# Constant matmuls and the order of the first loads in a six-layer attention kernel

**Profiler page.** The page is one execution under the profiler, slowest core; times in us unless marked ns, Lnnn a source line. Parts: engine busy times, 40 slices in busy tenths (PEclk is TensorE's granted clock), DMA queues, the critical chain, the costliest instruction groups (busy, mean ns, idle before and its releaser), DMA issues.

```text
span 274.7 us, 7631 instructions; the slowest of 8 cores (272.3 to 274.7 us)
## 1 busy us (share of the span) xinstructions
PE 255.2 (93%) x2626; PEld 176.1 (64%) x2626; DVE 232.1 (84%) x585; ACT 192.5 (70%) x354; POOL 162.9 (59%) x182
## 2 busy tenths in 40 slices
PE   7969799999999999999999999999999999998685
PEld 7626477567667567567567577577577577567564
DVE  5498998898899899899899899899899899797624
ACT  6566568767768768768768768768768767677532
POOL 6469656368368468468468468468468467358000
PEclk9998999999999999999999999999999999999999
DMA  6932552712741731742722642722732722402300
GB/s 147 305 118 54 132 166 61 212 57 48 172 130 33 185 118 31 168 149 47 189 99 51 154 145 52 189 90 58 161 130 58 200 75 58 98 4 64 75 10 10
DMA packets 18038, 29.56 MB, mean 108 GB/s; under 512 B 3024, under 2 KB 5328, under 8 KB 18000
## 3 DMA queue, kind: packets, MB, share of 16 engines
q1 hardware_dynamic: 17712, 28.95, 39.5%
q10 hardware_dynamic: 288, 0.13, 0.2%
HBM read 17.14 MB, written 0.13 MB: 63 GB/s over the span
## 4 chain that ended last, share of the span: by engine, by line
PE 58%; DVE 12%; issue 6%; ACT 5%; POOL 3%; ACTq 0%; DVEq 0%; POOLq 0%
PE proj L1324 21%; PE turn L1310 12%; PE mix L1403 8%; PE ffn L1425 7%; PE score L1371 4%; PE score L1358 2%; ACT gate L636 2%; DVE gate L951 2%; POOL rcos L436 1%; DVE hT L977 1%; POOL qkr L443 1%; DVE root L816 1%; DVE peak L879 1%; PE stats L1434 1%; ACT L630 1%
## 5 line engine op out<-in xcount | busy, mean ns | idle before, releaser
L1324 PE MATMUL proj<-wqkv,x_attn 128*128 128x512 f32 x144 | 79.6, 639 | 3.3 <-ACT sq L560 1.3
L436 POOL TENSOR_TENSOR rcos<-rcos,rsin 128x512 f32<-128x512 f32 x24 | 30.5, 1271 | 28.3 <-DVE rsin L857 21.3
L452 POOL TENSOR_TENSOR rsin<-q_raw,tables 128x512 f32<-128x512 f32 x24 | 30.5, 1271 | 25.4 <-ACT q_raw L567 25.4
L459 POOL TENSOR_TENSOR rcos<-rcos,rsin 128x512 f32<-128x512 f32 x24 | 30.5, 1272 | 14.3 <-DVE root_h L820 11.3
L848 DVE TENSOR_TENSOR rcos<-proj,tables 128x512 f32<-128x512 f32 x48 | 33.0, 688 | 6.0 <-ACT sq L560 3.0
L560 ACT ACTIVATE sq<-proj 128x512 f32<-128x512 f32 x48 | 28.0, 598 | 11.7 <-PE proj L1324 7.2
L1324 PEld LDWEIGHTS proj<-wqkv,x_attn 128*128 128x128 f32 x144 | 22.8, 197 | 14.8 <-issue 10.5
L1310 PE MATMUL turn<-ident,qkr 128*128 128x128 f32 x192 | 30.5, 282 | 1.5 <-ACT qT L599 0.4
L1403 PEld LDWEIGHTS mix<-v,pT 128*32 128x32 f32 x768 | 19.8, 109 | 18.6 <-issue 9.4
L834 DVE TENSOR_REDUCE ssum<-sq 128x16 f32<-128x1024 f32 x24 | 29.2, 1217 | 3.0 <-ACT sq L560 2.7
L466 POOL TENSOR_TENSOR qkr<-rcos,rnorm 128x512 f32<-128x512 f32 x24 | 25.0, 1043 | 10.5 <-issue 8.4
(11 more groups left out here) (118 smaller groups left out, 479.4 us busy)
## 6 DMA issues: line engine op xcount, KB each, us to landing
wqkv<-in_Wqkv_dram SPq DMA_DIRECT2D x36, 256.0 KB, 4.6
v<-vn SPq DMA_DIRECT2D x72, 128.0 KB, 2.4
wo<-in_Wo_dram SPq DMA_DIRECT2D x12, 256.0 KB, 4.6
v<-vn SPq DMA_DIRECT2D x36, 64.0 KB, 2.0
w<-in_W_dram SPq DMA_DIRECT2D x6, 342.0 KB, 4.5
w<-in_W_dram SPq DMA_DIRECT2D x6, 192.0 KB, 4.5
rotary<-in_rotary_dram SPq DMA_DIRECT2D x2, 160.0 KB, 6.0
rotary<-in_rotary_dram SPq DMA_DIRECT2D x2, 128.0 KB, 5.0
```

The source lines that it names most:

```text
L436: nc.gpsimd.tensor_tensor(rcos[:, h, K], rcos[:, h, K], rsin[:, h, K], ALU.add).then_inc(k_added[h], 1)
L452: nc.gpsimd.tensor_tensor(halves(rsin[:, h, Q]), halves(q_raw[:, h])[:, :, ::-1, :], rotary_table(u, Q, 1), ALU.mult).then_inc(q_rotated_s ...
L459: nc.gpsimd.tensor_tensor(rcos[:, h, Q], rcos[:, h, Q], rsin[:, h, Q], ALU.add).then_inc(q_added[h], 1)
L1324: nc.tensor.matmul(proj_bank[h if i == V else i][:, :], x_attn[:, tokens(u)], wqkv[:, layer(u) % 2, h, i], start=True, stop=True).then_inc ...
```

**Starting point.**

| what | us |
|---|---|
| time, median of 3 runs | 277.31 |
| lowest and highest run | 276.36, 277.7 |
| span in the profile, slowest core (7) | 274.7 |
| span in the profile, shortest core (4) | 272.3 |
| TensorE busy, core 7 | 255.2 |

**Computes.**

```python
x = L0_attn_x                      # (8, 256, 128), one sequence per core
xn = layernorm(x)
# first attention: 16 blocks of 16 tokens, q/k/v with biases, softmax
# the six layers: windowed attention (16 heads of 64, windows of 32, rotary), then a gated feed-forward
for i in range(6):
    y = attn_layer(shift_tokens(y), Wqkv[i], ...) + y
    y = ffn_layer(shift_tokens(y), ...) + y
out = x + first_attention(xn) + y  # y starts as xn
```

**Patch.** The load of the first attention's weights (`wT`) is issued before the loads of the second half's key and query weights, the windows' load after them. TensorE gets more constant matmuls up to the first value projection, and one of 512 columns becomes two of 128.

```diff
--- before.py
+++ after.py
@@ -341,10 +341,10 @@
             for i in (K, Q):
                 load_first(0, i)
                 sp.dma_start(rotary[:, i, 0:ANGLES + DIM_HEAD], rotary_d[:, i, 0:ANGLES + DIM_HEAD]).then_inc(loaded_rotary[i], 16)
+            sp.dma_start(wT[:, :, :], wqkvT_d).then_inc(loaded_first, 16)
             load_first(1, K)
             load_first(1, Q)
             sp.dma_start(windows[:, :, :], windows_d).then_inc(loaded_windows, 16)
-            sp.dma_start(wT[:, :, :], wqkvT_d).then_inc(loaded_first, 16)
             sp.dma_start(vectors[:, :], vectors_d).then_inc(loaded_vectors, 16)
             load_first(0, V)
             load_first(1, V)
@@ -1515,32 +1515,34 @@
                                      mean[:, 0:1].broadcast_to([P, columns]), start=True, stop=True)
 
             pe.wait_ge(mean_set, 1)
-            keep_busy(5, P)
+            keep_busy(7, P)
             pe.wait_ge(loaded_x, 16)
             pe.wait_ge(loaded_centring, 16)
             for t in range(TILES):
                 nc.tensor.matmul(first_bank[t][:, 0:P], centring[:, :], acc[:, tokens(t)],
                                  start=True, stop=True).then_inc(centred0, 1)
-            keep_busy(1, P)
             for t in range(TILES):
+                keep_busy(1, P)
                 pe.wait_ge(sq0_ready, t + 1)
                 nc.tensor.matmul(first_var[t][:, 0:2], sq0[:, tokens(t)], mean[:, :], start=True, stop=True).then_inc(var0_done, 1)
-            keep_busy(1, P)
+            keep_busy(3, P)
             pe.wait_ge(loaded_ident, 16)
             for t in range(TILES):
                 pe.wait_ge(rstd0_ready, t + 1)
                 pe.wait_ge(xc0_ready, t + 1)
                 nc.tensor.matmul(first_bank[t][:, 0:P], rstd0[:, t:t + 1].broadcast_to([P, P]), ident[:, :],
                                  start=True, stop=True).then_inc(rstd0_spread, 1)
-            keep_busy(1, P)
+            keep_busy(3, P)
 
             project(0, 0, K, (-1, 0, K))
             project(0, 0, Q, (-1, 0, K))
             first_project()
-            keep_busy(1, HALF)
+            keep_busy(2, P)
             project(0, 1, K, (0, 0, K))
             project(0, 1, Q, (0, 0, Q))
+            keep_busy(1, HALF)
             project(0, 0, V, (0, 1, K))
+            keep_busy(1, 2 * P)
             project(1, 0, K, (0, 0, V))
             turn_keys(0, 0, (-1, 0, K))
             project(0, 1, V, (0, 1, Q))
```

**Effect.** The edit saved 1.1% of the run time.

The changed kernel takes 274.02 us (median of 4 runs, 273.13 to 274.97); the kernel before takes 276.9 us over its 4 runs (276.36 to 277.7). The ratio is 0.9892, 95% interval 0.9863 to 0.9921, so 1.1% faster. The profiled execution took 273.13 us and has a span of 271.2 us on its slowest core.

A forecast was written before the change was run, and what follows sets the result against it. TensorE's serial chain in each core's first 22 us, held back by its rate and a weight load, was taken to bound it; slowest core 274.7 to 272.9 us, 1.8 us cut to 1.4 off 277.31: 275.9 us, range 274.6 to 277.4.

The forecast's parts named there:

- the core taken as the base: Slowest core, whole span: with no slow stretch left, one like the 273.4 us core, less 0.5 us: 272.9 us.
- The cost of the seven pairs: Ahead of the first projection: 0.25 us a pair at core 6's rate, 0.47 at core 7's; first projection 1.3 us later.
- The swap of one constant pair of 512 columns for two of 128: Before the second half's key projection: about 0.5 us less, so that projection starts some 0.5 us earlier.
- The wait for the load: At the first attention's projection: where passes were quick, TensorE idled 1.42 us for its weights; that wait goes.
- The slow stretch behind the gaps: Core 7, idle stretches at 16 to 20 us: fills in the two gaps remove the slow stretch behind, about 1.5 us.
- the mean clock of 0.994: Whole span: the two longest cores, 274.7 and 274.3 us, have this mean clock; core 1, at 1.000, took 273.4 us.
- Its own terms (0.5, 1.3 and 1.5 us): Core 7: 0.5 us at the second half's key projection, 1.3 us from quick passes, 1.5 us from the slow stretch.
- Some of that will be lost in later waits: Behind the beginning: later waits take part of the 1.8 us gain, leaving 1.4 us off 277.31 us.
- The way to slower: First projection: passes stay slow, seven pairs push it 3.3 us back, 1.3 us regained; about 279.3 us; slower 0.12.

**Why the prediction was wrong: the main mechanism right, its size half.**

The prediction was 275.9 us, 0.5% faster, with a range down to 274.6 us; the kernel took 274.02 us, 1.1% faster. The main cause is TensorE's rate in the first 12 us, which the added constant matmuls ahead of the first projection raise. Before, the four passes of the first key and query projection took 2.85 to 3.78 us on six of eight cores; with the added constant matmuls they take 1.88 to 1.95 us on all of them. With the seven added pairs ahead of the first projection taken out again, and all else kept, the kernel took 276.52 us, so 2.5 of the 2.9 us are lost without them. Over the profiled executions of the kernel before, of the one with only the load moved and of that one, 4 of 24 cores had quick passes; over the three kernels with all seven pairs (the changed one, that with the load back in its old place, that without the fills in the gaps), 24 of 24.

- **The step that failed: the core taken as the base.** The prediction said that with no slow stretch left (some 2 to 3 us around 20 us in which the granted clock falls to 0.50), the slowest core would be "a core like the 273.4 us one, less 0.5 us". It took the 0.5 us from core 6, whose passes were already quick (1.98 us), and put it on core 1, whose mean clock reads 1.000, as if only the load held that core back. Core 1's own rows say otherwise. First its windows in the kernel before (us of the window, busy time of each engine, granted clock under PEclk, DMA share, GB/s), then its timeline (start, us, operation, passes):

```profile
core 1: us, PE busy (x) PEld busy (x) DVE busy (x) ACT busy (x) POOL busy (x), PEclk, DMA share, GB/s
...
8.00:10.00 2.00, 2.00 (x5) 1.13 (x5) 1.40 (x6) 1.34 (x2) 1.30 (x5) 1.00 0.97 311
10.00:12.00 2.00, 2.00 (x5) 0.88 (x4) 1.29 (x2) 0.03 (x1) 0.00 (x0) 1.00 0.95 305
```

```profile
8.41 3.52 PE L1324 MATMUL proj<-wqkv,x_attn 128*128 128x512 f32 x4
...
13.94 1.88 PE L1324 MATMUL proj<-wqkv,x_attn 128*128 128x512 f32 x4
```

Core 1 in the changed kernel:

```profile
7.59 1.88 PE L1324 MATMUL proj<-wqkv,x_attn 128*128 128x512 f32 x4
...
11.22 1.95 PE L1324 MATMUL proj<-wqkv,x_attn 128*128 128x512 f32 x4
```

Before, the granted clock reads 1.00 while the four passes take 3.52 us. On core 7, two such passes took 2.04 us from 19.52 us on, where the clock reads 0.50:

```profile
core 7: us, PE busy (x) PEld busy (x) DVE busy (x) ACT busy (x) POOL busy (x), PEclk, DMA share, GB/s
...
20.00:22.00 2.00, 2.00 (x5) 0.82 (x4) 1.97 (x3) 0.20 (x1) 1.99 (x2) 0.50 0.00 0
```

That is 1.02 us a pass. The four early passes of the same core took 3.78 us, 0.95 us a pass, against 0.47 to 0.55 us where they are quick, so the slow passes of the beginning run at the same rate, the 1.2 GHz level. Core 1's key projection of the second half moved from 13.94 to 11.22 us, by 2.7 us and not 0.5 us, and its span fell from 273.4 to 270.4 us where the prediction had 272.9 us. In the mean of the cores that projection moved by 1.8 us. Had the passes been read on all cores (3.0 us in the mean), the change would have been sized as one that helps six cores in eight.

- **The cost of the seven pairs was mis-sized.** The prediction put the first projection 1.3 us later on a core like core 6, which left 0.5 us of gain at the second half's key projection; there that projection came 1.3 us earlier (12.98 to 11.69 us). The first projection came 0.7 us later on core 6 (7.33 to 8.05 us) and 0.1 us later in the mean (7.97 to 8.08 us). Two things pay for the pairs: centring had started at 3.4 us on core 6 but at 3.75 us in the mean, as it waited for its data, so that the pairs at the start cost 0.3 us and not 0.8 us; and what lies behind runs faster. With five pairs at the start instead of seven the pairs added behind them ran slowly on six of eight cores, the first projection started 1.1 us later still, and the kernel took 274.94 us. The swap of one constant pair of 512 columns for two of 128 was put at 0.5 us; from the first attention's projection to the key projection behind it, it saved 0.25 to 0.33 us.
- **The wait for the load: right.** 1.42 us of idle time on core 6 became none. With the load put back alone the kernel took 274.58 us, and TensorE waited 2.44 us for it on core 7. With the load moved alone the kernel took 276.53 us against 276.8 us, within its uncertainty: behind slow passes there is no wait to save.
- **The slow stretch behind the gaps: it went, but not for the reason given.** The prediction credited the fills in the two gaps (the constant matmuls before and behind the first value projection) with 1.5 us on core 7. Without them the kernel took 273.89 us. The stretch came back on 3 of 32 cores, against 47 of 128 before and 11 of 80 with the load moved alone, so the load and the early matmuls keep most of it away, and the fills in the gaps show no effect on the time. Its size was wrong too. From the second half's key projection to the first score, the kernel before took 11.0 to 11.2 us on the three cores that had the stretch and 10.35 to 10.36 us on the five that had not: it cost 0.65 to 0.8 us. The prediction took the mean clock of 0.994 as the mark of the longest cores, yet core 6 has it with 272.9 us, and core 2's 274.3 us hold 1.1 us of a last store that landed late. Core 6 in the kernel before:

```profile
core 6: 272.9 us, clock 0.994
```

- **On core 7 the sum came out by luck.** Its own terms (0.5, 1.3 and 1.5 us) would put that core at 271.4 us, and it took 271.2 us. But the second half's key projection came 2.3 us earlier and not 1.8 us, the stretch gave about 0.5 us and not 1.5 us, and 0.7 us came from a later wait that had no term.
- **"Some of that will be lost in later waits": none was.** On core 7 the gain is 2.8 us at the first score and 3.5 us at the first mix, as the wait there for the values' copies shrinks from 1.44 to 0.78 us (from 1.11 to 0.70 us in the mean of the cores; no run shows why). From unit 0's centring to the last one, both kernels take the same 224.7 us. The discount from 1.8 to 1.4 us had no row behind it. The first mix of core 7, before and after:

```profile
32.48 1.08 PE L1403 MATMUL mix<-v,pT 128*32 128x128 f32 x32 [1.44 <-DMA v<-vn]
```

```profile
29.01 1.08 PE L1403 MATMUL mix<-v,pT 128*32 128x128 f32 x32 [0.78 <-DMA v<-vn]
```

- **The way to slower** (the passes stay slow, 279.3 us) did not come about on any core.

The Trainium skill, "TensorE: Matmul & The Clock Gate", Part 1, says that half rate is the engine's resting state, that sustained activity releases it, and that the hardware looks on a schedule of its own which does not begin with the kernel. The traces agree as far as they go: with the same instructions the cores of the kernel before turned quick at anything from about 4.5 us (core 2) to about 12 us (core 7). Cores 0 and 6 began centring within 0.1 us of each other (3.30 and 3.40 us), and their four passes took 3.09 and 1.98 us, so the arrival of the data alone does not decide it. Why the added pairs make the turn come before the first projection on every core was not measured; the runs show only that they do.

**What to carry to other kernels.**

Read the rate of TensorE from the durations of one and the same pass on every core, not from the granted clock or its mean: here a clock of 1.000 stood beside passes that took 3.5 us instead of 1.9 us. Where the beginning is a serial chain and the slowest of several cores sets the time, constant matmuls ahead of the first projection can be nearly free (seven pairs cost 0.1 us in the mean here) and even out the luck of the cores; put them where TensorE waits for its first load, as those that come later are run at the slow rate if it is still slow. Then look at the granted clock of every core over the whole span: with only the two pairs at the start it fell to 0.81, and the kernel took 288.25 us. A load moved ahead pays only once the engine is quick enough to wait for it.

**What the runs showed of the hardware.**

- The record of the granted clock reads 1.00 from the start, though the passes are at the 1.2 GHz level until 4 to 12 us: four passes of 512 columns took 3.52 us with it at 1.00, and two took 2.04 us with it at 0.50.
- With only two constant pairs added at the start and the load ahead, the granted clock fell to 0.81 on two to eight cores in five executions of five, on core 3 at about 12 us and back to 1.00 between 160 and 180 us; these cores took 285.2 to 287.1 us where the others took 270.8 to 273.7 us. On the same chip the kernel before had it in none of ten executions and the one with five pairs at the start in none of seven; the three kernels with all seven pairs, none of them run beside it, had it in one of twelve, and the kernel before on another chip in three of nineteen.
